# A graph layer on eight cores: contiguous first loads in DRAM, one load issued by ScalarE, 16 instead of 8 warm-up matmuls

## The chip, the cores and the metric

The kernel runs on all 8 cores of one Trainium2 chip. Each core computes 1024 of the 8192 output rows; the cores don't talk to each other. The time is that of the slowest core, in microseconds (us) of the device. Every engine of a core (TensorE = PE, VectorE = DVE, ScalarE = ACT, GpSimd = POOL, SyncE = SP) has its own instruction stream; semaphores order them.

## The reference

With `adj` of 8192 x 8192 float32 (non-negative, sparse) and `x` of 8192 x 128 float32:

```python
pos, neg = (adj > 0).astype(f32), (adj < 0).astype(f32)
node = concat([pos @ x, neg @ x], axis=1) @ node_weight + node_bias   # node_weight: 256 x 128
edge = (adj @ x) @ edge_weight + edge_bias
out  = layernorm(x + relu(node) + edge, axis=-1)                        # eps 1e-5
```

## The kernel before

**Tiling.** A core owns two blocks of 512 output rows (`COLS`). The 8192 nodes that are summed over are cut into 16 units of 512 (`TILES` = 4 tiles of 128). One unit of one block is a matrix of 128 partitions x 2048 float32, 1 MB, and there are 32 of them (`ALL`), numbered g in the order of work: the first six units alternate between the blocks, then the rest of block 0, then the rest of block 1 (`order`, L68). In DRAM each unit lies as `adj[b, u]`, 128 rows of 8 KB. `x` lies as 128 rows of 32 KB (64 tiles of 128 x 128), rolled so that a core's own rows come first.

**Work on one unit.** VectorE makes the mask `raw > 0` (L387). ScalarE rounds `raw` to the precision of TensorE's fast float32 (`adj_hi`, L323), VectorE subtracts (`adj_lo`, L394). TensorE then does 20 matmuls of 128x128 by 128x512: per tile two with the mask (x_hi, x_lo; L528, L529) and three with adj (hi*hi, lo*hi, hi*lo; L539 to L541). `x` is split likewise (L308, L379). ScalarE also sums ReLU(-big * raw) (L314) to learn whether any entry is negative; if none is, the pass over the negative mask (L286 on) is not run. This ReLU for unit g - 2 comes after the rounding of unit g (`NEG_LAG`).

**Loads.** All loads are issued by SP, in one queue. The first five units are cut into pieces (`HEAD` = [4, 2, 2, 2, 2]: unit 0 in four pieces of 256 KB, units 1 to 4 in two of 512 KB; `load_in_pieces`, L250), the others are whole (`load_unit`, L242). `raw` has five buffers (`RAW_RING`), so unit g waits for the split and the ReLU of unit g - 5 (L246, L247). `x` is loaded in a first tile (64 KB), three tiles (192 KB), four tiles (256 KB), all into `x_own`, and seven chunks of 512 KB into `x_stage` (L85 to L87, L240). Weights and biases (L274 to L278) are issued right after unit 5, the biases as a broadcast of one 512-byte row to 128 partitions.

**The start.** SP issues x's first tile, then the first piece of adj, then x's tiles 1 to 3, and so on. ScalarE loads its table and runs a dummy square root (L338), which nothing waits for. TensorE runs 8 matmuls on zeros (`WARM_UP`, L564), then waits for data.

**The end.** Two projections with the weights, bias, ReLU, the residual and the normalisation of each block; that of the second block follows the last unit.

Of the kernel before, what the change touches and what calls it, by code (L numbers as in the profile page):

```python
# [23 lines left out]
F32R = mybir.dt.float32r  # L24
# [17 lines left out]
MIXED = 6  # L42
HEAD = [4, 2, 2, 2, 2]
NEG_LAG = 2
WARM_UP = 8


EVICT_AT, PROJECT_AT, SUM_AT, STATS_AT, SQRT_AT, NORM_AT, STORE_AT = 2, 2, 4, 5, 6, 7, 9
# [3 lines left out]
def adj_resnorm(nc, adj, x, w_node, b_node, w_edge, b_edge, out):  # L52
# [4 lines left out]
    OWN = BLOCKS * COLS // P * F  # L57
    X_WIDE = OWN
    X_UNITS = X_WIDE // (TILES * F)
    X_CHUNKS = x.shape[1] // X_WIDE  # L60
    LAST = BLOCKS - 1
    assert SUBS * F == COLS and BLOCKS == 2 and X_UNITS == 2 and len(HEAD) <= RAW_RING

# [4 lines left out]
    order = [(b, u) for u in range(MIXED) for b in range(BLOCKS)]  # L68
    order += [(b, u) for b in range(BLOCKS) for u in range(MIXED, UNITS)]

    def pieces(g):

        step = TILES // HEAD[g] if g < len(HEAD) else TILES
        return [(t, t + step) for t in range(0, TILES, step)]

    def through(g):

# [4 lines left out]
        return through(g) - len(pieces(g)) + i + 1  # L82


    x_pieces = [(t0 * F, t1 * F) for t0, t1 in ((0, 1), (1, TILES), (TILES, X_WIDE // F))]  # L85
    X_HEAD = len(x_pieces)
    x_pieces += [(k * X_WIDE, (k + 1) * X_WIDE) for k in range(1, X_CHUNKS)]  # L87

    x_first = [(order.index((0, c // (TILES * F))), c // F % TILES) for c, _ in x_pieces]

# [4 lines left out]
    with ExitStack() as stack:  # L95
# [8 lines left out]

        x_own = sbuf("x_own", [P, OWN], F32)
        x_stage = sbuf("x_stage", [P, X_RING, X_WIDE], F32)
        x_hi = sbuf("x_hi", [P, x.shape[1]], F32R)
        x_lo = sbuf("x_lo", [P, x.shape[1]], F32R)
        raw = sbuf("raw", [P, RAW_RING, WIDE], F32)
        adj_hi = sbuf("adj_hi", [P, SPLIT_RING, WIDE], F32R)  # L110
        adj_lo = sbuf("adj_lo", [P, SPLIT_RING, WIDE], F32R)
# [81 lines left out]
        def x_raw(n):  # L193
# [38 lines left out]
        def _(sp):  # L232
            def load_x(n):
                if n < X_HEAD:
                    sp.dma_start(x_raw(n), x[:, slice(*x_pieces[n])]).then_inc(x_head_loaded[n], 16)  # L235
                    return
                if n - X_HEAD >= X_RING:

                    sp.wait_ge(x_lo_ready, n - X_RING + 1)
                sp.dma_start(x_raw(n), x[:, slice(*x_pieces[n])]).then_inc(x_loaded[(n - X_HEAD) % X_RING], 16)  # L240

            def load_unit(g):  # L242
                b, u = order[g]
                if g >= RAW_RING:

                    sp.wait_ge(lo_ready, through(g - RAW_RING))  # L246
                    sp.wait_ge(negatives_added, g - RAW_RING + 1)  # L247
                sp.dma_start(raw[:, g % RAW_RING], adj[b, u]).then_inc(raw_loaded[g % RAW_RING], 16)

            def load_in_pieces(g):  # L250
                b, u = order[g]
                for i, (t0, t1) in enumerate(pieces(g)):
                    if g == 0:
                        for n in x_due(0, i):
                            load_x(n)
                    sp.dma_start(raw[:, g, cols(t0, t1)], adj[b, u, :, cols(t0, t1)]).then_inc(  # L256
                        head_loaded[piece(g, i) - 1], 16)

            def store(b, s0, s1, nth):
                sp.wait_ge(normed_ready, nth)  # L260
                sp.dma_start(out[b, :, s0 * F:s1 * F], normed[:, s0:s1].rearrange("p s f -> p (s f)")).then_inc(stored, 16)

            for g in range(ALL):
# [41 lines left out]
        def _(act):  # L305
# [343 lines left out]
```

## Time and profile before

| | before |
|---|---|
| runs | 175.1, 174.23, 175.29 us; median 175.1 |
| profiled execution | span 172.2 us (core 3; the cores lie from 168.1 to 172.2); no other time is listed for it |
| PE busy | 158.1 us (92%), 698 matmuls |
| DVE, ACT busy | 132.9 and 132.8 us (77% each) |
| DMA | 38.75 MB, mean 225 GB/s |
| chain that ended last | PE 73%, DMA 15%, SP's queue 5% |

The span runs from the first to the last instruction of one profiled execution on its slowest core. The chain is followed back from the last instruction, at each step to what released it. A share is an average over stages with different limits, so it says little of a single stage; for that there are stretches of time and the waits inside them. "SPq" is the time of an instruction that issues a DMA on SP's queue. In a timeline row, the bracket at the end says how long the engine had been idle before the instruction and what ended the idle time.

### The profile page before, as it was taken

The page shows a single profiled execution, that of the slowest core. Times are in us where ns is not written, and L with a number is a line of the kernel's source. Part 1 is how long each engine was busy: PE and PEld are TensorE (multiplying, and loading weights), DVE is VectorE, ACT ScalarE, POOL GpSimd, SP SyncE. Part 2 cuts the span into 40 slices and gives each one's busy share as a digit, 9 for nine tenths or more (in the row PEclk, how much of TensorE's full clock was granted, in tenths as well). Part 3 has the DMA queues.
Part 4 walks back from the last instruction along what each step waited for, and adds up shares of the span by engine and source line. Part 5 has one row for each costly group of instructions (what it writes and reads, how often), then busy time and mean ns, then how long its engine had stood idle before and what let it go on. Part 6 is the DMA issues. An engine that isn't in the chain of part 4 may idle for free.

```text
span 172.2 us, 1893 instructions; the slowest of 8 cores (168.1 to 172.2 us)
## 1 busy us (share of the span) xinstructions
PE 158.1 (92%) x698; PEld 127.5 (74%) x698; DVE 132.9 (77%) x128; ACT 132.8 (77%) x121; POOL 0.3 (0%) x6
## 2 busy tenths in 40 slices
PE   7198999993999999999999999999999999999970
PEld 2075888872777888888888888888888888888860
DVE  1095998824699968999998999899779979983344
ACT  4155979915699959999989999999998189996020
POOL 0000000000000000000000000000000000000000
PEclk9969999999699999999999999999999999999995
DMA  4799997399846999798989977868778633400002
GB/s 68 195 349 306 323 359 163 42 264 335 280 200 229 277 335 312 246 335 306 324 257 321 321 274 259 266 257 257 244 259 270 249 145 118 190 0 0 0 0 70
DMA packets 8219, 38.75 MB, mean 225 GB/s; under 512 B 912, under 2 KB 2064, under 8 KB 4752
## 3 DMA queue, kind: packets, MB, share of 16 engines
q1 hardware_dynamic: 8208, 38.60, 69.3%
q8 instruction: 7, 0.11, 0.3%
q14 instruction: 4, 0.03, 0.1%
HBM read 38.08 MB, written 0.52 MB: 224 GB/s over the span
## 4 chain that ended last, share of the span: by engine, by line
PE 73%; DMA 15%; SPq 5%; issue 2%; DVE 2%; ACT 1%; DVEq 0%
DMA raw<-adj 15%; PE mask_ps L528 14%; PE mask_ps L529 14%; PE edge_ps L539 14%; PE edge_ps L540 14%; PE edge_ps L541 14%; SPq L256 4%; PE edge_out_ps L547 1%; PE node_out_ps L547 1%; DVE mask L387 1%; SPq L235 1%; ACT relu_out L314 0%; PE mask_ps L547 0%; DVE normed L446 0%; SPq L240 0%
## 5 line engine op out<-in xcount | busy, mean ns | idle before, releaser
L394 DVE TENSOR_TENSOR adj_lo<-raw,adj_hi 128x2048 fp32r<-128x2048 f32 (+2 forms) x39 | 74.3, 1906 | 8.5 <-ACT adj_hi L323 7.8
L323 ACT ACTIVATE adj_hi<-raw 128x2048 fp32r<-128x2048 f32 (+2 forms) x39 | 62.4, 1604 | 20.9 <-DMA raw<-adj 19.3
L314 ACT ACTIVATE relu_out<-raw 128x2048 bf16<-128x2048 f32 x32 | 60.6, 1895 | 0.0
L528 PE MATMUL mask_ps<-mask,x_hi 128*128 128x512 f32 x128 | 51.4, 401 | 7.2 <-DVE mask L387 7.2
L387 DVE TENSOR_SCALAR mask<-raw 128x2048 fp32r<-128x2048 f32 (+2 forms) x39 | 40.2, 1030 | 17.2 <-DMA raw<-adj 13.9
L539 PE MATMUL edge_ps<-adj_hi,x_hi 128*128 128x512 f32 (+1 forms) x132 | 51.5, 390 | 0.4 <-DVE adj_lo L394 0.4
L540 PE MATMUL edge_ps<-adj_lo,x_hi 128*128 128x512 f32 (+1 forms) x132 | 51.0, 386 | 0.0
L529 PE MATMUL mask_ps<-mask,x_lo 128*128 128x512 f32 x128 | 51.0, 398 | 0.0
L541 PE MATMUL edge_ps<-adj_hi,x_lo 128*128 128x512 f32 (+1 forms) x132 | 50.8, 385 | 0.0
L528 PEld LDWEIGHTS mask_ps<-mask,x_hi 128*128 128x128 f32 x128 | 24.6, 192 | 13.9 <-issue 8.9
L539 PEld LDWEIGHTS edge_ps<-adj_hi,x_hi 128*128 128x128 f32 x132 | 25.1, 191 | 6.8 <-DVE adj_lo L394 2.0
L541 PEld LDWEIGHTS edge_ps<-adj_hi,x_lo 128*128 128x128 f32 x132 | 25.1, 190 | 5.0
L540 PEld LDWEIGHTS edge_ps<-adj_lo,x_hi 128*128 128x128 f32 x132 | 25.1, 190 | 4.7
L529 PEld LDWEIGHTS mask_ps<-mask,x_lo 128*128 128x128 f32 x128 | 24.8, 193 | 5.0
L379 DVE TENSOR_TENSOR x_lo<-x_stage,x_hi 128x1024 fp32r<-128x1024 f32 x7 | 8.5, 1218 | 0.0
L308 ACT ACTIVATE x_hi<-x_stage 128x1024 fp32r<-128x1024 f32 x7 | 7.3, 1042 | 0.0
L314 ACT ACTIVATION_READ_ACCUMULATOR relu_out<-raw 128x1 f32 x32 | 6.0, 188 | 0.0
L334 ACT ACTIVATE std<-mean_var,eps_sb 128x2 f32<-128x2 f32 (+1 forms) x3 | 0.9, 296 | 6.3 <-DVE mean_var L435 6.3
L326 ACT ACTIVATE edge_support<-edge_ps 128x512 f32<-128x512 f32 x2 | 1.2, 588 | 5.9 <-PE edge_ps L541 5.9
L565 PE MATMUL mask_ps<-warm 128*128 128x512 bf16 x8 | 3.6, 631 | 1.2 <-DVE warm L450 1.2
L565 PEld LDWEIGHTS mask_ps<-warm 128*128 128x128 bf16 x8 | 1.0, 142 | 2.8 <-issue 1.6
L379 DVE TENSOR_TENSOR x_lo<-x_own,x_hi 128x128 fp32r<-128x128 f32 (+2 forms) x3 | 1.5, 510 | 2.0 <-ACT x_hi L308 2.0
(32 smaller groups left out, 27.1 us busy)
## 6 DMA issues: line engine op xcount, KB each, us to landing
raw<-adj SPq DMA_DIRECT2D x27, 1024.0 KB, 6.7
raw<-adj SPq DMA_DIRECT2D x8, 512.0 KB, 11.5
x_stage<-x SPq DMA_DIRECT2D x7, 512.0 KB, 9.5
raw<-adj SPq DMA_DIRECT2D x4, 256.0 KB, 7.2
x_own<-x SPq DMA_DIRECT2D x1, 256.0 KB, 5.9
out<-normed SPq DMA_DIRECT2D x1, 256.0 KB, 2.0
out<-normed SPq DMA_DIRECT2D x2, 128.0 KB, 1.8
x_own<-x SPq DMA_DIRECT2D x1, 192.0 KB, 6.9
```

What stands on the lines that cost most here:

```text
L256: sp.dma_start(raw[:, g, cols(t0, t1)], adj[b, u, :, cols(t0, t1)]).then_inc(head_loaded[piece(g, i) - 1], 16)
L308: act.activation(x_hi[:, slice(*x_pieces[n])], x_raw(n), ACT.Copy).then_inc(x_hi_ready, 1)
L314: act.activation(relu_out[:, g % 2], raw[:, g % RAW_RING], ACT.Relu, scale=NEG_SCALE, accum_out=neg_sums[:, g:g + 1]).then_inc(negatives_a ...
L323: act.activation(adj_hi[:, g % SPLIT_RING, span], raw[:, g % RAW_RING, span], ACT.Copy).then_inc(hi_ready, 1)
L379: dve.tensor_tensor(x_lo[:, span], x_raw(n), x_hi[:, span].bitcast(F32), ALU.subtract).then_inc(x_lo_ready, 1)
L387: dve.tensor_scalar(mask[:, g % MASK_RING, span], raw[:, g % RAW_RING, span], 0.0, None, ALU.is_gt).then_inc(mask_ready, 1)
L394: dve.tensor_tensor(adj_lo[:, g % SPLIT_RING, span], raw[:, g % RAW_RING, span], adj_hi[:, g % SPLIT_RING, span].bitcast(F32), ALU.subtrac ...
L528: pe.matmul(into[:], x_tile(x_hi, u, t), mask_unit[:, cols(t, t + 1)], start=first, stop=False)
L529: mm = pe.matmul(into[:], x_tile(x_lo, u, t), mask_unit[:, cols(t, t + 1)], start=False, stop=last)
L539: pe.matmul(into[:, rows], x_tile(x_hi, u, t), hi, start=first and t == t0, stop=False)
L540: pe.matmul(into[:, rows], x_tile(x_hi, u, t), lo, start=False, stop=False)
L541: mm = pe.matmul(into[:, rows], x_tile(x_lo, u, t), hi, start=False, stop=last and t == t1 - 1)
```

## The change

Three edits.

1. **Layout.** The host packs each of the first five units as its pieces one after the other, each piece contiguous (128 rows of 2 KB or 4 KB with no gap), and `x` as its ten pieces one after the other. The destination in SBUF, the number of transfers and their sizes stay. The whole units (g from 5 on) lie as before. The second pass reads a packed unit back with a rearranged view.
2. **Issue.** The first piece of adj (256 KB) is issued by ScalarE, as its first instruction, ahead of the wait for the constants and of the table load. SP issues x's first tile and goes on with x's tiles 1 to 3.
3. **Warm-up.** 16 instead of 8 matmuls on zeros.

```diff
-WARM_UP = 8
+WARM_UP = 16
+X_PIECES = [P, 3 * P, 4 * P] + [8 * P] * 7
...
+def head_pieces(g):
+    step = TILES // HEAD[g] if g < len(HEAD) else TILES
+    return [(t, t + step) for t in range(0, TILES, step)]
...
+        def x_source(n):
+            c0, c1 = x_pieces[n]
+            return x[c0 * P:c1 * P].rearrange("(p w) -> p w", p=P)
+
+        def adj_source(g, i):
+            b, u = order[g]
+            t0, t1 = pieces(g)[i]
+            return adj[b, u, t0 * COLS * P:t1 * COLS * P].rearrange("(p w) -> p w", p=P)
...
-                    sp.dma_start(x_raw(n), x[:, slice(*x_pieces[n])]).then_inc(x_head_loaded[n], 16)
+                    sp.dma_start(x_raw(n), x_source(n)).then_inc(x_head_loaded[n], 16)
...
-                sp.dma_start(raw[:, g % RAW_RING], adj[b, u]).then_inc(raw_loaded[g % RAW_RING], 16)
+                sp.dma_start(raw[:, g % RAW_RING], adj_source(g, 0)).then_inc(raw_loaded[g % RAW_RING], 16)
...
                 for i, (t0, t1) in enumerate(pieces(g)):
+                    if (g, i) == (0, 0):
+                        continue
                     if g == 0:
                         for n in x_due(0, i):
                             load_x(n)
-                    sp.dma_start(raw[:, g, cols(t0, t1)], adj[b, u, :, cols(t0, t1)]).then_inc(
-                        head_loaded[piece(g, i) - 1], 16)
+                    sp.dma_start(raw[:, g, cols(t0, t1)], adj_source(g, i)).then_inc(head_loaded[piece(g, i) - 1], 16)
...
+            for n in x_due(0, 0):
+                load_x(n)
             for g in range(ALL):
...
+            act.dma_start(raw[:, 0, cols(*pieces(0)[0])], adj_source(0, 0)).then_inc(head_loaded[0], 16)
             act.wait_ge(constants_set, 2)
             act.activation(std[:, 0:1], eps_sb[:], ACT.Sqrt)
...
+        tiled = rows.reshape(blocks, COLS, units, TILES, P).transpose(0, 2, 4, 3, 1)
+        packed = np.empty((blocks, units, P * WIDE), rows.dtype)
+        for g, (b, u) in enumerate(work_order(blocks, units)):
+            packed[b, u] = np.concatenate([tiled[b, u, :, t0:t1].reshape(-1) for t0, t1 in head_pieces(g)])
```

## Rows read from the trace of the kernel before

**Rows 1.** Spans of the cores: us from first to last instruction, mean granted clock.

```profile
core 1: 168.1 us, clock 0.994
...
core 3: 172.2 us, clock 0.970
...
core 7: 171.8 us, clock 0.993
```

**Rows 2.** TensorE's timeline, core 3: start, duration, engine, line, operation [idle before <-releaser].

```profile
48.11 0.39 PE L528 MATMUL mask_ps<-mask,x_hi 128*128 128x512 f32 x1
48.34 0.39 PE L529 MATMUL mask_ps<-mask,x_lo 128*128 128x512 f32 x1
...
49.94 0.50 PE L539 MATMUL edge_ps<-adj_hi,x_hi 128*128 128x512 f32 x1
```

**Rows 3.** The same view, cores 1 and 7 in this order, unit 7.

```profile
45.73 0.50 PE L539 MATMUL edge_ps<-adj_hi,x_hi 128*128 128x512 f32 x1 [0.57 <-DVE adj_lo L394]
...
49.53 0.50 PE L539 MATMUL edge_ps<-adj_hi,x_hi 128*128 128x512 f32 x1 [0.85 <-DVE adj_lo L394]
```

**Rows 4.** Timelines of SP, ScalarE and VectorE, core 3, units 6 and 7.

```profile
27.60 0.33 SPq L248 DMA_DIRECT2D raw<-adj  x1
31.39 19.41 SPq L248 DMA_DIRECT2D raw<-adj  x4
...
40.47 1.91 ACT L323 ACTIVATE adj_hi<-raw 128x2048 fp32r<-128x2048 f32 x1 [5.44 <-DMA raw<-adj]
...
45.64 1.92 ACT L323 ACTIVATE adj_hi<-raw 128x2048 fp32r<-128x2048 f32 x1 [1.37 <-DMA raw<-adj]
...
47.59 2.29 DVE L394 TENSOR_TENSOR adj_lo<-raw,adj_hi 128x2048 fp32r<-128x2048 f32 x1 [0.73 <-ACT adj_hi L323]
```

**Rows 5.** The start, core 3: timelines of SP, ScalarE and TensorE.

```profile
0.73 0.38 SPq L235 DMA_DIRECT2D x_own<-x  x1
1.17 0.42 SPq L256 DMA_DIRECT2D raw<-adj  x1
1.64 0.42 SPq L235 DMA_DIRECT2D x_own<-x  x1
2.10 3.44 SPq L256 DMA_DIRECT2D raw<-adj  x3
...
0.73 1.28 ACT L338 ACT_TABLE_LOAD   x1 [0.73 <-PEq L640]
...
2.67 0.31 ACT L308 ACTIVATE x_hi<-x_own 128x128 fp32r<-128x128 f32 x1 [0.44 <-DMA x_own<-x]
8.05 0.63 ACT L323 ACTIVATE adj_hi<-raw 128x512 fp32r<-128x512 f32 x1 [5.07 <-DMA raw<-adj]
14.48 1.06 ACT L323 ACTIVATE adj_hi<-raw 128x1024 fp32r<-128x1024 f32 x1 [3.33 <-DMA raw<-adj]
...
1.19 3.60 PE L565 MATMUL mask_ps<-warm 128*128 128x512 bf16 x8 [1.19 <-DVE warm L450]
8.62 0.77 PE L528 MATMUL mask_ps<-mask,x_hi 128*128 128x512 f32 x1 [3.84 <-DVE mask L387]
```

**Rows 6.** Stretches of core 3; last three columns: granted clock, DMA share, GB/s.

```profile
2.00:4.50 2.50, 2.50 (x7) 0.76 (x5) 0.29 (x1) 0.52 (x3) 0.00 (x0) 1.00 0.76 99
4.50:8.00 3.50, 0.28 (x1) 0.00 (x0) 0.00 (x0) 0.00 (x0) 0.00 (x0) 1.00 0.74 202
8.00:16.00 8.00, 6.91 (x23) 5.22 (x24) 5.53 (x11) 4.30 (x7) 0.00 (x0) 0.79 0.99 313
16.00:24.00 8.00, 7.64 (x34) 5.98 (x33) 8.00 (x10) 6.62 (x8) 0.00 (x0) 1.00 1.00 334
28.00:34.00 6.00, 6.00 (x29) 4.95 (x28) 4.93 (x5) 6.00 (x6) 0.00 (x0) 1.00 0.40 47
```

**Rows 7.** DMA issues by line: KB each, median us to landing.

```profile
x_own<-x SPq DMA_DIRECT2D x1, 64.0 KB, 1.9
...
b_edge_sb<-b_edge SPq DMA_DIRECT2D x1, 64.0 KB, 12.5
```

More of the change, by code:

```diff
@@ L44, with work_order @@
 NEG_LAG = 2
-WARM_UP = 8
+WARM_UP = 16
+X_PIECES = [P, 3 * P, 4 * P] + [8 * P] * 7
+def work_order(blocks, units):
+    order = [(b, u) for u in range(MIXED) for b in range(blocks)]
+    return order + [(b, u) for b in range(blocks) for u in range(MIXED, units)]
+def head_pieces(g):
+    step = TILES // HEAD[g] if g < len(HEAD) else TILES
+    return [(t, t + step) for t in range(0, TILES, step)]
 EVICT_AT, PROJECT_AT, SUM_AT, STATS_AT, SQRT_AT, NORM_AT, STORE_AT = 2, 2, 4, 5, 6, 7, 9
@@ L59, in adj_resnorm @@
     X_UNITS = X_WIDE // (TILES * F)
-    X_CHUNKS = x.shape[1] // X_WIDE
+    X_TOTAL = x.shape[0] // P
     LAST = BLOCKS - 1
@@ L65, in adj_resnorm @@
     FIRST_DONE = MIXED + UNITS
[L68 to L74, printed above, removed]
+    order = work_order(BLOCKS, UNITS)
+    pieces = head_pieces
     def through(g):
@@ L82, in piece @@
         return through(g) - len(pieces(g)) + i + 1
-    x_pieces = [(t0 * F, t1 * F) for t0, t1 in ((0, 1), (1, TILES), (TILES, X_WIDE // F))]
-    X_HEAD = len(x_pieces)
-    x_pieces += [(k * X_WIDE, (k + 1) * X_WIDE) for k in range(1, X_CHUNKS)]
+    x_ends = np.cumsum([0] + X_PIECES).tolist()
+    x_pieces = list(zip(x_ends[:-1], x_ends[1:]))
+    X_HEAD = x_pieces.index((X_WIDE, 2 * X_WIDE))
+    assert x_ends[-1] == X_TOTAL
     x_first = [(order.index((0, c // (TILES * F))), c // F % TILES) for c, _ in x_pieces]
@@ L106, in adj_resnorm @@
         x_stage = sbuf("x_stage", [P, X_RING, X_WIDE], F32)
-        x_hi = sbuf("x_hi", [P, x.shape[1]], F32R)
-        x_lo = sbuf("x_lo", [P, x.shape[1]], F32R)
+        x_hi = sbuf("x_hi", [P, X_TOTAL], F32R)
+        x_lo = sbuf("x_lo", [P, X_TOTAL], F32R)
         raw = sbuf("raw", [P, RAW_RING, WIDE], F32)
@@ L239, in load_x @@
                     sp.wait_ge(x_lo_ready, n - X_RING + 1)
-                sp.dma_start(x_raw(n), x[:, slice(*x_pieces[n])]).then_inc(x_loaded[(n - X_HEAD) % X_RING], 16)
+                sp.dma_start(x_raw(n), x_source(n)).then_inc(x_loaded[(n - X_HEAD) % X_RING], 16)
             def load_unit(g):
-                b, u = order[g]
                 if g >= RAW_RING:
@@ L247, in load_unit @@
                     sp.wait_ge(negatives_added, g - RAW_RING + 1)
-                sp.dma_start(raw[:, g % RAW_RING], adj[b, u]).then_inc(raw_loaded[g % RAW_RING], 16)
+                sp.dma_start(raw[:, g % RAW_RING], adj_source(g, 0)).then_inc(raw_loaded[g % RAW_RING], 16)
             def load_in_pieces(g):
-                b, u = order[g]
                 for i, (t0, t1) in enumerate(pieces(g)):
+                    if (g, i) == (0, 0):
+                        continue
                     if g == 0:
@@ L291, in _ @@
                         sp.wait_ge(mask_ready, through(g - RAW_RING))
-                    sp.dma_start(raw[:, g % RAW_RING], adj[k // UNITS, k % UNITS]).then_inc(raw_loaded[g % RAW_RING], 16)
+                    before = order.index((k // UNITS, k % UNITS))
+                    n = len(pieces(before))
+                    sp.dma_start(raw[:, g % RAW_RING].rearrange("p (n w) -> p n w", n=n),
+                                 adj[k // UNITS, k % UNITS].rearrange("(n p w) -> p n w", n=n, p=P)).then_inc(
+                        raw_loaded[g % RAW_RING], 16)
                 for n, span in enumerate(again):
@@ L629 @@
         rows = adj[core * own:(core + 1) * own][:, nodes]
+        tiled = rows.reshape(blocks, COLS, units, TILES, P).transpose(0, 2, 4, 3, 1)
+        packed = np.empty((blocks, units, P * WIDE), rows.dtype)
+        for g, (b, u) in enumerate(work_order(blocks, units)):
+            packed[b, u] = np.concatenate([tiled[b, u, :, t0:t1].reshape(-1) for t0, t1 in head_pieces(g)])
+        x_rows = x[nodes].reshape(N // P, P, F).transpose(1, 0, 2).reshape(P, N // P * F)
+        ends = np.cumsum([0] + X_PIECES)
         inputs.append({
-            "adj": np.ascontiguousarray(
-                rows.reshape(blocks, COLS, units, TILES, P).transpose(0, 2, 4, 3, 1)).reshape(blocks, units, P, WIDE),
-            "x": np.ascontiguousarray(x[nodes].reshape(N // P, P, F).transpose(1, 0, 2)).reshape(P, N // P * F),
+            "adj": packed,
+            "x": np.concatenate([x_rows[:, c0:c1].reshape(-1) for c0, c1 in zip(ends[:-1], ends[1:])]),
             "w_node": np.ascontiguousarray(L0_gnn_node_weight),
```

## The prediction

> **What bounds the kernel now.** I read the spans of the cores first [rows 1]: 168.1 to 172.2 us, core 3 the slowest. Then, in TensorE's timeline, the last real idle gap on each core before the closing eviction. On core 7 it ends at 49.53, on core 1 at 45.73 [rows 3]: each time the matmul at L539 that waited for adj_lo of unit 7, the eighth unit. From there to the end of the span it is 171.8 - 49.53 = 122.3 us and 168.1 - 45.73 = 122.4. Core 3 runs the same matmul at 49.94 [rows 2], 122.3 us ahead of its end. So the tail is a constant of about 122.3 us in which TensorE never starves, and a core's time is the moment when unit 7 is split, plus that constant. Whatever the change does must be seen at this moment, which I call T7.
>
> What sets T7 is the data [rows 4]: unit 7 has landed at 45.64, then 1.9 us of ScalarE and 2.3 us of VectorE, 49.94. TensorE has slack there. If nothing starved it, it would need 7 x 20 + 8 = 148 matmuls at 0.23 us (48.11 to 48.34 in [rows 2]), 34.0 us, from 8.62 on, plus 8 x (0.45 - 0.23) = 1.8 us for some eight matmuls at the slow cadence (the warm-ups: 3.60 us for 8, 0.45 each, [rows 5]): 44.4 us, 5.5 before T7. Unit 7's transfer is issued at 31.39 and needs 14 us, unit 6's is issued at 27.60, when the ReLU of unit 1 ends, and is used at 40.47. In the stretches of the DMA queue [rows 6] the reason is plain: 47 GB/s from 28 to 34 us, where the weights and the two broadcast biases pass; the b_edge broadcast lands 12.5 us after its issue [rows 7]. The change doesn't touch that. It is started by the release of raw buffers, though, and these by ScalarE, which early on keeps waiting for pieces (5.07 us before the first at 8.05, 3.33 before the first of unit 1 at 14.48, [rows 5]). So if the first four megabytes come earlier by d, I expect the releases, the bias stretch, T7 and the end to come earlier by about d.
>
> **The change, part by part.**
>
> *ScalarE issues the first adj piece.* SP issues x at 0.73 and the adj piece at 1.17; the next issue is at 1.64 [rows 5]. Without it every later load of SP is issued 0.47 us earlier, and the adj piece leaves at 0.73 instead of 1.17, 0.44 earlier. SP then stands still inside the three issues from 2.10 (3.44 us for three that take 0.42 each), so the engines are the bound behind it; moving the start of a bound chain by 0.44 to 0.47 is worth at most that. On ScalarE the issue comes ahead of the table load (1.28 us from 0.73): that ends at 2.46 instead of 2.01, then comes a square root on one column, and the first x activation runs at 2.67. Cost 0 to 0.2 us, hidden behind the adj piece, which is there only at 8.05. I take a gain of 0.45; the bounds are 0 (the two queues share the engines, so the first piece may be no earlier) and 0.47.
>
> *Contiguous x and adj pieces.* Nothing is added or removed: as many transfers, of the same sizes, with rows of the same length in each partition; only the DRAM side moves, from a pitch of 8 KB (adj pieces) and 32 KB (x) to none. Units 5 to 31 were contiguous before and stay so. The bounds are read from core 3's stretches [rows 6]. From 2.0 to 4.5 us it moves 99 GB/s, from 4.5 to 8.0 us 202, from 8 to 16 us 313, from 16 to 24 us 334. The first two hold 248 + 707 = 955 KB, which at 334 GB/s would take 2.9 us instead of 6.0. So the upper end of the gain is 3.1 us: the slow start would have to be wholly due to the pitch. The lower end of a gain is 0, and for a loss see the rivals. For the pitch speaks that the slow stretch is exactly that of the narrow pieces (x at 32 KB pitch with rows of 0.5 to 2 KB). Against it speaks that the adj pieces of units 1 to 4 have the 8 KB pitch too, and x's second chunk the 32 KB one, and these pass from 8 to 24 us at 313 to 334, the highest rates of these rows. The bulk of the rows is nearest to "the pitch costs nothing"; only the start speaks for it. I take 1.0 us, a third of the upper end.
>
> The Trainium skill speaks against more: DMA: Bandwidth & Descriptors, "Latency and other measured facts", has copies lose rate by row pitch at 2 MiB and above, against 207 GB/s at 512 KiB, far over the 32 KB here. By that rule this part of the sum would be 0. The same section gives HBM access 0.2 us on average and 2 us at high load, which would make the slow start a matter of eight cores starting together. No row here separates the two.
>
> *The seven later x chunks* are contiguous as well. No engine waits for them in this trace beside the DMA's own share; 0.
>
> *Sixteen warm-up matmuls.* The eight take 3.60 us from 1.19 [rows 5]. Eight more take another 3.6 us at that cadence, until 8.4, or 8 x 0.23 = 1.8 us at the faster one, until 6.6. The first real matmul is at 8.62, less the gain in data. If the data gained all of 3.5 us it would be ready at 5.1, and the warm-ups would hold TensorE for 1.5 to 3.3 us. That is inside the 5.5 us of slack. In return the first 8 or so real matmuls, now at half clock (0.79 granted on average from 8 to 16 us, [rows 6]), may run at 0.23 instead of 0.45, 1.8 us of TensorE; also slack, as it is the data that sets T7. Either way 0. What is late next if this cover is gone is TensorE itself, and it would then be worth those 1.8 us.
>
> *The host's packing and the second pass over adj* (L286 on) cost 0: no transfer was issued from L292 in this trace, where the 27 whole units all come from L248.
>
> **The sum.** The profiled execution spans 172.2 us; no time of its own is listed for it. The three runs have a median of 175.1, so 2.9 us lie around the span. New span: 172.2 - 0.45 - 1.0 = 170.75; with the 2.9 us, 173.65. I say 173.7. The slowest of eight cores counts, and T7 is spread over 4.2 us among them, so a gain on one core counts only if all the late ones have it.
>
> **Rivals.**
>
> 1. *The layout brings nothing.* The slow start is that of eight cores beginning at once, and the pitch costs nothing. Then only ScalarE's issue counts, or not even that: 175.1 - 0.45 = 174.65, up to 175.1. For it: the 8 to 24 us stretches. By the rule on row pitch above, this is what happens. Chance 0.26 (174.6 to 176.8 with the spread of runs).
>
> 2. *The pitch is the slow start.* 175.1 - 3.1 - 0.45 = 171.5; from a gain of 1.75 in all on it counts as faster by over 1%. For it: 99 and 202 GB/s against 313. TensorE's slack of 5.5 us covers it. Chance 0.29 (below 172.6).
>
> 3. *Contiguous blocks crowd.* 64 KB of x, or 256 KB of adj, now lie side by side, and sixteen DMA engines of a core read them at the same moment. This trace shows small compact sources going badly: from 28 to 34 us, 47 GB/s while weights and biases pass, 12.5 us for 64 KB of b_edge, whereas x's first 64 KB, at 32 KB pitch, landed in 1.9 us [rows 6, 7]. If the 512 KB of x_own moved at half of the 202 GB/s of their stretch, that would be 512/101 - 512/202 = 2.5 us more, 175.1 + 2.5 - 0.45 = 177.2. It turns the sign once these 512 KB pass below 172 GB/s, and is slower by over 1% below 108. Against it: whole units are contiguous and run well, and the bias rows are the same 512 bytes read 128 times, a far harder case. Chance 0.09.
>
> My forecast, a partial gain between the first two (172.6 to 174.6), has 0.36, the largest share: 1.0 us for the layout is nearer to "nothing" than to "all", as the rows are.
>
> **Chances and range.** Under 1% (1.75 us) a measurement of this kernel can't be told from no change: the three runs alone spread over 1.06 us. Faster by over 1% (below 173.35): rival 2 with 0.29, and a quarter of my own case, 0.09, together 0.38. Within: the rest of my case, 0.27, and rival 1 with 0.26, together 0.53. Slower by over 1% (over 176.85): rival 3 with 0.09. Range: 171.3, the full gain with 0.2 for the spread of the slowest core, to 175.6, no gain with half of the runs' spread; left out are the crowding case and the far ends of rivals 1 and 2, some 0.2 together.
>
> **What would show it.** In the changed kernel's profile: ScalarE's queue issues raw at about 0.73 and SP's second issue is x at 1.17 (step one). The stretch 2.0 to 8.0 us well above 955 KB on core 3, and the first adj activation before 7.5 (step two); if these stay at about 250 + 700 KB and 8.0, rival 1 is right. The warm-ups end between 6.6 and 8.4 and the first real matmuls come 0.23 apart (step three). The 122.3 us from T7 to the end is unchanged on every core. I am wrong in the mechanism if the first pieces come earlier and T7 doesn't, which would mean that the bias stretch grows by what was gained, or if the tail changes.

## The result and the profile after

| | before | after |
|---|---|---|
| median (lowest to highest) | 174.66 us (173.15 to 175.29), 4 runs | 172.46 us (171.22 to 173.72), 4 runs |
| span of the profiled execution | 172.2 us, core 3 | 171.2 us, core 5 |
| spans of the eight cores, mean | 168.1 to 172.2, 170.8 | 165.0 to 171.2, 168.3 |

The median of before is that of the three runs ahead and a fourth, 173.15. The ratio is 0.9868, 95% interval 0.982 to 0.9916: faster by 1.3%, which is 2.3 us where 1.45 had been forecast. In the two profiled executions the mean of the cores fell by 2.5 us, but the slowest core by only 1.0 us. Runs in which the cores of one die (0 to 3, or 4 to 7) are slowed, or that lie over 1.5% above the fastest of their kernel, are left out of every ratio here, which leaves 3 of 11 runs of e6 and 2 of 4 of e11. Two questions follow: where the 2.3 us come from, and whether the slowest core really gains less than the mean.

The page of the kernel after, first its head and its chain:

```profile
span 171.2 us, 1909 instructions; the slowest of 8 cores (165.0 to 171.2 us)
...
PE 159.3 (93%) x706; PEld 128.0 (75%) x706; DVE 133.0 (78%) x128; ACT 132.9 (78%) x121; POOL 0.3 (0%) x6
...
PE 68%; DMA 17%; DVE 3%; SPq 3%; ACT 3%; issue 3%; DVEq 0%; ACTq 0%
```

Eight more matmuls, the warm-ups, and the same work on the other engines. The chain still spends a sixth of the span on the DMA.

**The start.** The timeline of core 5, the slowest, at the beginning (start, duration, engine, line, operation; in brackets the idle time before it and what ended it), the counterpart of [rows 5]:

```profile
0.73 0.85 SPq L255 DMA_DIRECT2D x_own<-x  x2
...
0.73 0.40 ACTq L362 DMA_DIRECT2D raw<-adj  x1
1.16 1.28 ACT L364 ACT_TABLE_LOAD   x1 [1.16 <-PEq L671]
...
3.61 0.31 ACT L333 ACTIVATE x_hi<-x_own 128x128 fp32r<-128x128 f32 x1 [0.96 <-DMA x_own<-x]
3.86 0.63 ACT L348 ACTIVATE adj_hi<-raw 128x512 fp32r<-128x512 f32 x1
...
11.28 1.06 ACT L348 ACTIVATE adj_hi<-raw 128x1024 fp32r<-128x1024 f32 x1 [1.48 <-DMA raw<-adj]
```

Both queues issue at 0.73. The first piece of adj is split at 3.86 instead of 8.05, the first of unit 1 at 11.28 instead of 14.48. x's first tile is used at 3.61 instead of 2.67: it now shares the DMA engines with the adj piece, and nothing needs it before that piece is there. The stretches of the same core (TensorE's, the weight loads', VectorE's, ScalarE's and GpSimd's busy time, the granted clock, the DMA engines' share, GB/s), against [rows 6]:

```profile
2.00:4.50 2.50, 2.50 (x9) 0.99 (x8) 0.47 (x2) 1.53 (x5) 0.00 (x0) 1.00 1.20 209
4.50:8.00 3.50, 3.17 (x15) 1.79 (x13) 1.95 (x5) 1.36 (x3) 0.00 (x0) 1.00 0.89 265
8.00:16.00 8.00, 7.06 (x29) 5.00 (x28) 6.69 (x11) 4.54 (x6) 0.00 (x0) 1.00 1.01 323
...
27.00:31.00 4.00, 4.00 (x19) 3.32 (x18) 3.45 (x4) 4.00 (x4) 0.00 (x0) 1.00 0.76 21
```

From 2 to 8 us it moves 209 x 2.5 + 265 x 3.5 = 1450 KB, where 955 passed before. Over the eight cores the first stretch has 213 GB/s on average (before: 48, and core 3 of the rows was the best of them), the second 242 (184). From 8 us on the rates differ little: 324 where 312 were, from 8 to 16 us. The last of these lines is the next problem: 21 GB/s from 27 to 31 us, while weights and biases pass.

**What became of it.** Units 6 and 7 on ScalarE, then what TensorE does with them, core 5, against [rows 4] and [rows 2]:

```profile
38.30 1.91 ACT L348 ACTIVATE adj_hi<-raw 128x2048 fp32r<-128x2048 f32 x1 [6.05 <-DMA raw<-adj]
...
44.52 1.92 ACT L348 ACTIVATE adj_hi<-raw 128x2048 fp32r<-128x2048 f32 x1 [2.42 <-DMA raw<-adj]
```

```profile
39.68 0.76 PE L554 MATMUL mask_ps<-mask,x_hi 128*128 128x512 f32 x1 [3.92 <-DVE mask L413]
...
48.83 0.50 PE L565 MATMUL edge_ps<-adj_hi,x_hi 128*128 128x512 f32 x1
```

The matmul at 48.83 is the one that the prediction called T7, and 171.2 - 48.83 = 122.4: the tail is the one that was forecast, on this core. T7 came 1.1 us earlier than on core 3 before (49.94).

The table has the means over the eight cores of one profiled execution each: when ScalarE splits the first piece of unit 0, the first of unit 1, the last of unit 3, unit 7, and the mean span.

| | unit 0 | unit 1 | unit 3 | unit 7 | mean span |
|---|---|---|---|---|---|
| before | 7.93 | 14.67 | 23.73 | 44.21 | 170.8 |
| after | 3.95 | 11.6 | 21.07 | 41.48 | 168.3 |
| gain | 3.98 | 3.07 | 2.66 | 2.73 | 2.5 |

About 2.7 us survive the first four megabytes, and on the mean of the cores reach the end nearly whole.

**The slowest core.** That it gained 1.0 us where the mean gained 2.5 is for the most part the draw of two executions. In every execution whose spans are on record the time is 1.7 to 1.9 us above the span of its slowest core. By this the profiled execution of before is one of about 174.0 us (an estimate), 0.7 under its median, and that of the kernel after, 172.98 us, is 0.5 over its own. The experiments e1 and e3 below have more executions. For e1 the slowest core falls from 173.6 us (mean of 13) to 170.6 (mean of 8), the mean of the cores from 171.1 to 167.9: 3.1 and 3.2 us. For e3 (16 and 7 executions) it is 2.0 and 2.8. So the slowest core loses a part of the gain in one of the two, and hardly any in the other.

What such a loss can be is seen in the traces. TensorE now waits 3.92 us ahead of unit 6 on core 5, 3.33 on core 2 and 3.28 on core 0; on core 3 before it was 2.94, on core 7 2.10. The row of core 0, and the split of its unit 7 on VectorE:

```profile
39.69 0.77 PE L554 MATMUL mask_ps<-mask,x_hi 128*128 128x512 f32 x1 [3.28 <-DVE mask L413]
...
47.71 0.39 PE L565 MATMUL edge_ps<-adj_hi,x_hi 128*128 128x512 f32 x1
```

```profile
44.50 2.29 DVE L420 TENSOR_TENSOR adj_lo<-raw,adj_hi 128x2048 fp32r<-128x2048 f32 x1 [0.72 <-ACT adj_hi L348]
```

adj_lo of unit 7 is done at 44.50 + 2.29 = 46.79, yet TensorE takes it at 47.71. The reason stands in the stretches of core 0; the third line is core 2, over the first stretch:

```profile
39.70:43.00 3.30, 3.30 (x8) 2.62 (x9) 2.74 (x2) 2.87 (x4) 0.00 (x0) 0.50 0.98 372
43.00:46.80 3.80, 3.80 (x19) 3.10 (x17) 3.08 (x3) 3.80 (x3) 0.00 (x0) 1.00 0.87 267
...
39.70:43.00 3.30, 2.44 (x10) 1.73 (x11) 2.40 (x2) 2.50 (x4) 0.00 (x0) 1.00 0.95 338
```

After the idle time of 3.28 us the granted clock is 0.50, its lower level of 1.2 GHz, and 8 matmuls pass in 3.30 us; then it is 1.00 again, and 19 pass in 3.80. Core 0 loses 0.9 us to this. Core 5 has the same 0.50 from 39.7 to 43.0, but its unit 7 comes so late (adj_lo is there at 48.77) that it doesn't count. Core 2 kept the full clock after 3.33 us, so the length of the wait alone doesn't decide.

Which cores wait long goes with the bias loads. On cores 0, 2, 5 and 6, where TensorE idles 2.75 to 3.92 us ahead of unit 6, b_edge lands 11.2 to 13.1 us after its issue; on the other four, with 1.4 us or less, 8.8 to 10.3.

### The profile page after: what moved, and what is told of

Same layout as the page of the kernel before. It is cut to its first block, busy times and chain, and to the rows that moved or that the text cites. A ratio compares the mean times of both kernels' runs of the same rounds, so it can differ in the third digit from the quotient of the medians.

```text
span 171.2 us, 1909 instructions; the slowest of 8 cores (165.0 to 171.2 us)
## 1 busy us (share of the span) xinstructions
PE 159.3 (93%) x706; PEld 128.0 (75%) x706; DVE 133.0 (78%) x128; ACT 132.9 (78%) x121; POOL 0.3 (0%) x6
## 4 chain that ended last, share of the span: by engine, by line
PE 68%; DMA 17%; DVE 3%; SPq 3%; ACT 3%; issue 3%; DVEq 0%; ACTq 0%
DMA raw<-adj 17%; PE edge_ps L565 13%; PE edge_ps L566 13%; PE edge_ps L567 13%; PE mask_ps L554 13%; PE mask_ps L555 13%; SPq L276 2%; DVE adj_lo L420 2%; ACT adj_hi L348 2%; PE edge_out_ps L573 1%; PE node_out_ps L573 1%; SPq L255 1%; ACT x_hi L333 1%; PE mask_ps L573 0%; DVE normed L472 0%
## 5 line engine op out<-in xcount | busy, mean ns | idle before, releaser
L413 DVE TENSOR_SCALAR mask<-raw 128x2048 fp32r<-128x2048 f32 (+2 forms) x39 | 40.2, 1032 | 17.0 <-DMA raw<-adj 9.8
L591 PE MATMUL mask_ps<-warm 128*128 128x512 bf16 x16 | 5.0, 479 | 1.2 <-DVE warm L476 1.2
L591 PEld LDWEIGHTS mask_ps<-warm 128*128 128x128 bf16 x16 | 1.8, 120 | 3.8 <-issue 1.8
```

The source lines that it names most:

```text
L413: dve.tensor_scalar(mask[:, g % MASK_RING, span], raw[:, g % RAW_RING, span], 0.0, None, ALU.is_gt).then_inc(mask_ready, 1)
L591: pe.matmul(mask_ps[LAST][:], warm[:, 0:P], warm[:], start=True, stop=True)
```

## The experiments

Each kernel stands against the kernel before on the same chip (e1, e2, e4 and e9 ran on one chip, e3, e5, e6 and e11 on a second, e12 to e15 on a third). Two theories of the gain: the old layout made the slow start, and the contiguous pieces bring the time; or the layout brings little, and the gain is that of the issue on ScalarE and of the warm-ups. Of what is late next: the bias loads hold up the DMA and with it T7, against the bias stretch being hidden or unavoidable. Nothing of the computation is left out in any of them.

### e1_sp_issues: SP issues the first piece of adj again

```diff
-            act.dma_start(raw[:, 0, cols(*pieces(0)[0])], adj_source(0, 0)).then_inc(head_loaded[0], 16)
...
-                    if (g, i) == (0, 0):
-                        continue
```

> The changed kernel with the first adj piece issued by SP again (contiguous layout and 16 warm-ups kept). If the layout carries the gain (theory A), the first adj activation still comes near 4 to 4.5 us, the first piece of unit 1 near 12, and the time stays within 0.5 us of the changed kernel, about 172.5 (ratio 0.985 to 0.990). If ScalarE's own queue carries it (theory B), the first adj activation goes back to about 8, the first piece of unit 1 to 14 to 15, and the time to about 174.5 (0.998 to 1.0).

Measured: 172.81 us (10 runs) against 175.45, ratio 0.9819 (0.9775 to 0.9863). The whole gain is there without ScalarE's issue. Its slowest core, core 3, at the start:

```profile
2.00:4.50 2.50, 2.50 (x7) 0.91 (x6) 0.68 (x2) 0.91 (x4) 0.00 (x0) 1.00 0.91 149
```

```profile
4.11 0.63 ACT L344 ACTIVATE adj_hi<-raw 128x512 fp32r<-128x512 f32 x1 [1.25 <-DMA raw<-adj]
...
11.69 1.06 ACT L344 ACTIVATE adj_hi<-raw 128x1024 fp32r<-128x1024 f32 x1 [1.66 <-DMA raw<-adj]
```

On the mean of the cores the first piece is split at 5.37 instead of 3.95, between the two values expected, and the last piece of unit 3 at 21.53 instead of 21.07. That is 0.46 us, near the predicted term, but four other kernels with the start of the kernel after (e3, e4, e9, e13) have 21.16 to 21.32 there, so 0.2 to 0.5 is what can be said. In the time it can't be found: the mean span is 168.3 in both. The rate from 2.0 to 4.5 us is 110 GB/s on the mean, half of the 213 of the kernel after, and yet the time is as good: what counts is when the units are complete. x's first tile lands in 1.8, 1.8 and 1.9 us here on cores 0, 3 and 5, and in 2.7, 3.4 and 2.9 us in the kernel after: the adj piece issued beside it delays it by about a microsecond.

### e2_old_layout: ScalarE's issue and 16 warm-ups, all data as before

```diff
-            return x[c0 * P:c1 * P].rearrange("(p w) -> p w", p=P)
+            return x[:, c0:c1]
...
-            return adj[b, u, t0 * COLS * P:t1 * COLS * P].rearrange("(p w) -> p w", p=P)
+            return adj[b, u, :, cols(t0, t1)]
```

> The changed kernel with x and adj laid out in DRAM as before (ScalarE's issue and 16 warm-ups kept). Theory A (layout): the start is slow again, first adj activation near 8 us, ratio 0.995 to 1.0, about 174.2. Theory B (queue): first adj activation near 4, unit 1 near 12, ratio 0.985 to 0.990. If both are needed, both this run and the one with SP's issue lie between, 0.990 to 0.995.

Measured: 175.72 us (4 runs, 173.37 to 176.68) against 175.45 (13 runs, 174.44 to 176.75). By the medians the gain is gone; with four runs so far apart a small rest of it can't be excluded. The stretch from 2.0 to 4.5 us on its slowest core, core 2, and its wait for unit 1:

```profile
2.00:4.50 2.50, 2.50 (x8) 0.95 (x7) 0.00 (x0) 0.64 (x2) 0.00 (x0) 1.00 0.96 107
```

```profile
13.69 1.06 ACT L346 ACTIVATE adj_hi<-raw 128x1024 fp32r<-128x1024 f32 x1 [4.14 <-DMA raw<-adj]
```

On the mean of the cores the first piece is split at 7.6, the first of unit 1 at 14.37 and the last of unit 3 at 22.73 us. Set beside the others this weighs the two edits (before has 8 warm-ups, the other three 16):

| layout | first adj piece issued by | 2 to 4.5 us | unit 0 | unit 1 | unit 3 | mean span |
|---|---|---|---|---|---|---|
| old (before) | SP | 48 GB/s | 7.93 | 14.67 | 23.73 | 170.8 |
| old (e2) | ScalarE | 105 | 7.6 | 14.37 | 22.73 | 170.5 |
| contiguous (e1) | SP | 110 | 5.37 | 12.15 | 21.53 | 168.3 |
| contiguous (after) | ScalarE | 213 | 3.95 | 11.6 | 21.07 | 168.3 |

The rate of the first 2.5 us needs both edits. The arrivals and the span need the layout: at unit 3 it brings 2.2 us with SP's issue and 1.7 with ScalarE's, while the issue brings 1.0 and 0.5, of which 0.3 and none are left in the mean span. This settles the first question: the layout carries the gain, and the part of the other two edits is too small for these times.

### e3_warm8: the kernel after with 8 warm-ups

```diff
-WARM_UP = 16
+WARM_UP = 8
```

> The changed kernel with 8 warm-up matmuls. T7 is set by the data in it, so my step says no difference: ratio 0.982 to 0.988, the first eight or so real matmuls 0.43 us apart, and a shorter wait of TensorE before unit 6. Rival: the start is TensorE's as well once the data come early, and the 8 more are worth up to 1.8 us: then the ratio is 0.992 to 0.997.

Measured: 173.16 us (10 runs), ratio 0.9886 (0.9831 to 0.9941) beside 0.9868 (0.982 to 0.9916) for 16: no difference that can be told, though the interval reaches into the rival's band (0.992 to 0.997). In the traces unit 7 is split at 41.57 instead of 41.48, and the mean span is 168.5 instead of 168.3. TensorE's timeline on core 5, first with 8, then the same rows of the kernel after:

```profile
1.19 3.59 PE L591 MATMUL mask_ps<-warm 128*128 128x512 bf16 x8 [1.19 <-DVE warm L476]
4.76 0.77 PE L554 MATMUL mask_ps<-mask,x_hi 128*128 128x512 f32 x1
5.32 0.63 PE L555 MATMUL mask_ps<-mask,x_lo 128*128 128x512 f32 x1
...
7.57 0.47 PE L554 MATMUL mask_ps<-mask,x_hi 128*128 128x512 f32 x1 [0.88 <-DVE mask L413]
```

```profile
1.18 4.95 PE L591 MATMUL mask_ps<-warm 128*128 128x512 bf16 x16 [1.18 <-DVE warm L476]
5.78 0.58 PE L554 MATMUL mask_ps<-mask,x_hi 128*128 128x512 f32 x1
6.20 0.39 PE L555 MATMUL mask_ps<-mask,x_lo 128*128 128x512 f32 x1
6.43 0.40 PE L565 MATMUL edge_ps<-adj_hi,x_hi 128*128 128x512 f32 x1
...
7.62 0.47 PE L554 MATMUL mask_ps<-mask,x_hi 128*128 128x512 f32 x1 [0.33 <-DVE mask L413]
```

With 8 the first tile starts a microsecond earlier and its first two matmuls are slower; both kernels then wait for the next mask and go on at 7.6. The data hides the warm-ups either way.

### e5_old_x and e6_old_adj: only x, or only adj, at the old pitch

The edits are the two halves of e2: e5 has x's rows 32 KB apart, e6 the pieces of adj 8 KB apart.

> The changed kernel with only x back at the 32 KB pitch (adj pieces contiguous, ScalarE's issue, 16 warm-ups). If x's pitch is what makes the start slow (A1), core rates from 2.0 to 4.5 us fall from about 210 to about 100 GB/s or less, the first piece of unit 1 lands at 14 to 15 instead of 11.3 to 12.0, and the time is about that of the old layout (ratio 0.995 to 1.0). If the adj pieces' 8 KB pitch is (A2), nothing changes against the changed kernel: unit 1 near 11.6, ratio 0.980 to 0.988.

> The changed kernel with only the adj pieces back at the 8 KB pitch (x contiguous, ScalarE's issue, 16 warm-ups). A1 (x): unit 1 near 11.6 us, ratio 0.980 to 0.988. A2 (adj): slow start, unit 1 at 14 to 15, ratio 0.995 to 1.0. If both pitches share the loss, this run and the one with x's pitch lie near 0.990 to 0.993 each.

Measured, e5: 173.95 us (10 runs), ratio 0.9906 (0.9861 to 0.9951), between the two bands that were expected: a part of the gain goes with x. e6: median 174.83 of 11 runs, 171.55 to 176.27, in two groups, against 175.79 for before. Its ratio of 0.9799 (0.9722 to 0.9876) rests on the lowest three, so its time stays undecided, and the profiled execution is used for the start alone. The start of both is clear. The stretch from 2.0 to 4.5 us on core 6, first e5, then e6:

```profile
2.00:4.50 2.50, 2.50 (x8) 0.95 (x7) 0.31 (x2) 1.37 (x4) 0.00 (x0) 1.00 0.99 242
```

```profile
2.00:4.50 2.50, 2.50 (x7) 0.91 (x6) 0.00 (x0) 0.64 (x2) 0.00 (x0) 1.00 0.59 49
```

The means over the cores, one profiled execution each:

| x | adj | 2 to 4.5 us | unit 0 | unit 1 | unit 3 |
|---|---|---|---|---|---|
| pitched | pitched (e2) | 105 GB/s | 7.6 | 14.37 | 22.73 |
| contiguous | pitched (e6) | 83 | 7.75 | 13.78 | 22.5 |
| pitched | contiguous (e5) | 241 | 4.34 | 12.53 | 21.66 |
| contiguous | contiguous (after) | 213 | 3.95 | 11.6 | 21.07 |

adj's pitch of 8 KB makes the slow start: making adj alone contiguous brings 1.84 us at unit 1 and 1.07 at unit 3, x alone 0.59 and 0.23, both 2.77 and 1.66. x's pitch shows later: from 8 to 16 us the cores move 305 GB/s on the mean in e5 and 324 in e6 and in the kernel after.

In e5 the early gain was not carried through as in the kernel after: against before it is 2.07 us at unit 3 and 0.83 at unit 7, and 1.7 in the mean of the cores over its ten runs. From unit 3 to unit 7 lies the bias stretch, and there one execution differs from the next.

### e4_late_bias: weights and biases behind unit 9 instead of unit 5

```diff
-BIAS_AT = 12
+BIAS_AT = 16
...
-                if g == RAW_RING:
+                if g == 9:
```

> The changed kernel with the five loads of weights and biases issued behind unit 9 instead of unit 5, and the bias of x added at unit 16 instead of 12. If the slow stretch (18 GB/s from 27 to 31 us) is those loads and sets the moment T7 at which unit 7 is split (theory C), T7 becomes TensorE's: about 6.5 + 148 x 0.23 + 1 to 2 of stalls = 42 to 43 on every core instead of 42.7 to 48.9, and the time is 122.3 + 42.5 + 2.9 = about 167.7 (ratio 0.955 to 0.965). Rival: the slow stretch is the release of raw buffers, which comes too late; then it stays and the time stays near 172.4 (0.985 to 0.990).

Measured: 168.72 us (4 runs), ratio 0.9623 (0.9549 to 0.9697); spans 164.4 to 166.6. Unit 7 is split 3.8 us earlier than in the kernel after (37.66 on the mean), and there is no idle time of TensorE from 25 to 70 us on cores 0, 2 and 5. So the loads at this place held back T7.

### e9_rep_bias: same place, but the biases lie as 128 copies in DRAM

```diff
-                    sp.dma_start(b_edge_sb[:], b_edge.partition_broadcast(P)).then_inc(weights_loaded, 16)
+                    sp.dma_start(b_edge_sb[:], b_edge).then_inc(weights_loaded, 16)
...
-            "b_edge": np.ascontiguousarray(L0_gnn_edge_bias),
+            "b_edge": np.tile(np.asarray(L0_gnn_edge_bias), (P, 1)),
```

(and the same for `b_node`)

> The changed kernel, but the two biases lie in DRAM as 128 copies of the row (64 KB each), so that the loads at the same place read 128 different rows instead of one row 128 times. If the one row read by all DMA engines is the cause (C1), the stretch from 26 to 31 us moves over 200 GB/s on all cores, b_edge lands in about 6 us as w_edge does, and the time falls to about 168 (0.955 to 0.970). If it is the five transfers of 512-byte rows as such (C2), the stretch stays and the time is about 172.4 (0.985 to 0.990).

Measured: 169.19 us (4 runs), ratio 0.967 (0.9602 to 0.9738); spans 164.1 to 165.6, 1.5 us apart instead of 6.2. The DMA issues (KB each, us from issue to landing), core 5, first the kernel after, then e9:

```profile
b_node_sb<-b_node SPq DMA_DIRECT2D x1, 64.0 KB, 10.1
b_edge_sb<-b_edge SPq DMA_DIRECT2D x1, 64.0 KB, 13.1
```

```profile
b_node_sb<-b_node SPq DMA_DIRECT2D x1, 64.0 KB, 6.1
b_edge_sb<-b_edge SPq DMA_DIRECT2D x1, 64.0 KB, 6.5
```

Over the eight cores b_edge takes 8.8 to 13.1 us in the kernel after and 6.4 to 6.9 in e9.

The stretch of e9 in which core 5 of the kernel after moved 21 GB/s, first on core 1, its slowest, then on core 5:

```profile
27.00:31.00 4.00, 4.00 (x19) 3.13 (x18) 3.87 (x4) 4.00 (x4) 0.00 (x0) 1.00 0.90 194
```

```profile
27.00:31.00 4.00, 4.00 (x20) 3.30 (x19) 3.45 (x5) 4.00 (x4) 0.00 (x0) 1.00 1.02 357
```

The other cores of e9 lie between 159 and 360 GB/s, so not all are over the 200 that were expected. The bytes, the issues and their place are the same; only the source differs, 128 rows instead of one row read 128 times. So the repeated reading of one row is the cause of the stretch that the prediction saw in [rows 6, 7] and took as given. TensorE's timelines have no idle gap from 15 us to the closing part on any core: the bound is now TensorE itself. The three weight loads and the place are unchanged, so by themselves they don't make the stretch. The place has a part all the same, as e4 escapes it with the single row still in use, see the last section.

### e12_before_rep: the kernel before, with the copied biases alone

> The kernel before, with nothing changed but the biases as 128 copies in DRAM. If the one row read 128 times is worth about 3.5 us by itself (C1; 0.967 against 0.982 to 0.987 on top of the change), and the slow start about 2.5 us beside it, the ratio is 0.978 to 0.985, with the start as slow as in the kernel before and no stretch under 150 GB/s from 28 to 34 us. If the bias stretch only matters once the start is fast, the ratio is 0.99 to 1.0.

Measured: 172.16 us (4 runs) against 175.27, ratio 0.9807 (0.9756 to 0.9857). Core 5, its slowest (170.9 us), at the start and in the bias stretch:

```profile
2.00:4.50 2.50, 2.50 (x7) 0.76 (x5) 0.29 (x1) 0.52 (x3) 0.00 (x0) 1.00 0.53 21
27.00:31.00 4.00, 4.00 (x19) 3.31 (x18) 4.00 (x5) 4.00 (x5) 0.00 (x0) 1.00 0.79 277
```

The slow start is that of before (50 GB/s on the mean from 2.0 to 4.5 us), and the bias stretch is gone. The two cures are about additive: 1.9% here and 1.3% for the change make 3.2%, and e9, which has both, has 3.3%. Here TensorE is the bound, and the faster start is worth as much as before: from e12 to e9 the mean span falls from 168.2 to 164.6 (one execution each, on two chips).

### e13_rep_late: copied biases and the late place

> The changed kernel with the biases as 128 copies and all five loads of weights and biases behind unit 9. Each edit alone gave 0.967 and 0.962. Both are cures of the same stretch, so together they should give no more: 0.960 to 0.967, about 168.5, TensorE without a wait over 1 us after unit 1 has come. If each cures something of its own, 0.945 to 0.955.

Measured: 167.23 us (4 runs) against 175.27, ratio 0.9564 (0.9489 to 0.9639), the lowest of all, and between the two bands that were expected. It can't be told from e4 or e9 alone by their intervals; the two remove the same stretch. TensorE's waits on core 3, its slowest (165.7 us; in total, times, longest):

```profile
PE mask_ps L554 <- DVE mask L413: 1.9, 1, 1.9
PE mask_ps L591 <- DVE warm L476: 1.2, 1, 1.2
```

Against before it is 4.4% faster, and by the two ratios (0.9564 / 0.9868) 3% faster than the kernel after.

### e14_rep_old_x, e15_rep_old_adj, e11_rep_warm8: the three parts again, without the bias stretch

With the bias stretch gone, TensorE is the bound, and the parts of the start could be weighed without it. e14 is e9 with x at the old pitch, e15 is e9 with adj at the old pitch, e11 is e9 with 8 warm-ups.

> The changed kernel with the biases as 128 copies in DRAM, and only x back at the 32 KB pitch. A2 (adj): the start stays fast, 230 to 250 GB/s from 2.0 to 4.5 us, ratio 0.965 to 0.972 (unit 1 up to 1 us later in two of eight cores). A1 (x): 0.978 to 0.987.

> The changed kernel with the biases as 128 copies in DRAM (169.2 us, ratio 0.967), and only the adj pieces back at the 8 KB pitch. The bias stretch, which blurs T7, is gone here, so the layouts can be told apart. If adj's pitch makes the start slow (A2, which the traces of the two half-layouts favour: 45 to 125 GB/s from 2.0 to 4.5 us with adj's pitch, 232 to 250 with x's), the first adj activation is at 6.6 to 8.8 us, unit 1 at 12.3 to 15.3, and the ratio is 0.978 to 0.987 (2 to 3 us worse). If x's pitch is the cause (A1), 0.965 to 0.970.

> The changed kernel with the biases as 128 copies in DRAM and 8 warm-up matmuls, against the same with 16 (169.2 us, ratio 0.967). There TensorE hardly waits after 14 us, so the slow cadence at the start can no longer hide: 8 to 9 matmuls x 0.20 = 1.6 to 1.8 us, less the 1 us and more that 16 warm-ups delay the first real matmul and the waits for unit 1: ratio 0.970 to 0.977. If warm-ups are worth nothing here either, 0.967.

| | median us (4 runs) | ratio | 95% | mean span | 2 to 4.5 us |
|---|---|---|---|---|---|
| e9 | 169.19 | 0.967 | 0.9602 to 0.9738 | 164.6 | 210 GB/s |
| e14, x pitched | 169.85 | 0.9697 | 0.9638 to 0.9755 | 167.0 | 223 |
| e15, adj pitched | 170.40 | 0.9733 | 0.9697 to 0.9769 | 166.6 | 87 |
| e11, 8 warm-ups | 170.66 | 0.9633 | 0.9521 to 0.9745 | - | - |

All the intervals overlap that of e9, so no part's share of the time is settled. The ratios of e15 and e11 lie outside every band that was expected for them (0.978 to 0.987 or 0.965 to 0.970 for e15, 0.970 to 0.977 or 0.967 for e11). e11 has the highest median and the lowest ratio, on two runs and another chip, which says how little such differences carry (no profile of it is used). What shows again is where the start comes from: the last piece of unit 3 is split at 21.6 us in e14 and 22.5 in e15, as in e5 and e6, and at 21.2 in e9. Still the mean span of e14 is no shorter than that of e15, so the start alone doesn't order them. Core 2 of e15:

```profile
2.00:4.50 2.50, 2.50 (x7) 0.91 (x6) 0.00 (x0) 0.64 (x2) 0.00 (x0) 1.00 0.71 56
```

```profile
7.22 0.31 ACT L331 ACTIVATE x_hi<-x_own 128x128 fp32r<-128x128 f32 x1 [4.56 <-DMA x_own<-x]
8.12 0.63 ACT L346 ACTIVATE adj_hi<-raw 128x512 fp32r<-128x512 f32 x1 [0.59 <-DMA raw<-adj]
```

Here x's first tile is 64 KB and contiguous, and it is still there only at 7.2, while in e9, with the adj piece beside it contiguous as well, it is split at 3.7 on the mean: the pitched piece of adj, in flight at the same time, holds up what passes beside it.

## Why the prediction came out as it did

**What bounds the kernel: held.** The data of unit 7 sets T7 and the tail is constant, nearly: on the mean, from the split of unit 7 to the end, 126.6 us before and 126.8 after. The early gain was carried through nearly one to one (2.66 us at unit 3, 2.73 at unit 7, 2.5 in the mean span), as the first part said; e5 shows that a single execution can lose over 1 us of it on the way.

**The forecast itself.** The 172.46 us lie inside the range, but not where most of the chances were: below 172.6, the band of rival 2 (0.29), and faster by over 1%, which had 0.38 against 0.53 for no more than 1%. The sum had the right terms and one of them too small.

**The 2.9 us around the span: misread, without harm.** They set the median of three runs against the span of an execution that is none of them. The distance is 1.7 to 1.9 us in every execution on record. As the same 175.1 is the start of the sum either way, the forecast doesn't change.

**ScalarE's issue, 0.45 us: right in the arrivals, not to be found in the time.** e1 has unit 3 later by 0.46 (0.2 to 0.5, with the kernels that share the start) and the same mean span. Inside its own bounds (0 to 0.47) the lower end was nearer in the time. With the old layout the issue is worth 1.0 us at unit 3 (e2 against before), over the upper bound, in one execution; 0.3 of it is left in the mean span. The cost on ScalarE was put at 0 to 0.2; in fact its first activation of x moved by 0.9 us (2.67 to 3.61), since x's tile has to share the engines. It was hidden, as said, behind the adj piece. The Trainium skill, DMA: Bandwidth & Descriptors, "Issuing engines are not separate DMA queues", has transfers started by different engines interleave on the same 16 DMA engines and saves only issue time by that; x's tile at 1.8 us in e1 and 3.4 in the kernel after agrees.

**The layout, 1.0 us: the term that was mis-sized.** The whole change measured 2.3 us (1.5 to 3.1 by the interval), and the layout carries it: e1, without ScalarE's issue, has 1.8%, 3.2 us (2.4 to 3.9), and in the arrivals at unit 3 the layout is worth 1.7 to 2.2. That is about twice my value, between it and the upper end of 3.1. The step that failed is "the bulk of the rows is nearest to 'the pitch costs nothing'". I had taken the pieces of units 1 to 4, which have the 8 KB pitch too and pass at 313 to 334 GB/s from 8 us on, as the nearest rows. They were not: from 8 us on the same pitch costs little (324 GB/s in e6 as in the kernel after), in the first 8 us much. The rows for the disputed stretch were in the trace, and I read one core of them: core 3 with 99 GB/s was the best of eight, the mean was 48, and three cores had 17 to 19. A start that bad, and differing fivefold between cores with the same transfers, was a reason to go nearer to the upper end. Rival 2, which gave 171.5, had the mechanism; it was too large because the rate from 2 to 8 us rose to 213 and 242 GB/s and not to 334, and a part of that rise is ScalarE's issue (e1: 110 and 271). The Trainium skill's row on pitch (the same page, "Latency and other measured facts": 207 GB/s at a pitch of 512 KiB, 164 at 2 MiB) would have had 0 here by my reading, and against it e5 and e6 measured 241 and 83 GB/s with adj contiguous or 8 KB apart. The measurement decides: a pitch far below those of that row cost half of the rate or more, for the first microseconds.

**Why a pitch matters only at the start is not settled.** That eight cores begin at once is no cause by itself, as they also do so in the kernel after and move 213 GB/s on the mean. It can still be a condition for it. No kernel here varied the pitch itself, or started the cores apart.

**The warm-ups, 0 us: nothing speaks against it** (e3). On core 5 they ended at 6.13 and not between 6.6 and 8.4: sixteen took 4.95 us where eight slow and eight fast ones would need 3.6 + 1.8 = 5.4, so fewer than eight ran at the slow cadence. The first two real matmuls came 0.42 apart (5.78, 6.20), the next 0.23 (6.43), and that brought nothing, as TensorE waits for the next mask anyway.

**Crowding, rival 3: wrong.** Contiguous pieces ran faster, not slower. What it pointed to as evidence, the 12.5 us of b_edge, was real and had another cause, the single row that is read 128 times.

**What I left out.** I had named TensorE's slack, but no price for its clock after it has waited. The price was in the trace. On core 3 before, where [rows 2] begin later, TensorE idled 2.94 us before unit 6, and then eight matmuls came 0.43 us apart instead of 0.23:

```profile
41.84 0.47 PE L528 MATMUL mask_ps<-mask,x_hi 128*128 128x512 f32 x1 [2.94 <-DVE mask L387]
42.15 0.43 PE L529 MATMUL mask_ps<-mask,x_lo 128*128 128x512 f32 x1
42.38 0.63 PE L528 MATMUL mask_ps<-mask,x_hi 128*128 128x512 f32 x1
42.81 0.63 PE L529 MATMUL mask_ps<-mask,x_lo 128*128 128x512 f32 x1
```

From there it ran without a gap and came to the matmul of T7 just when adj_lo was done (47.59 + 2.29 = 49.88, [rows 4]). The 5.5 us of slack are what it would have had without the wait ahead of unit 6; at T7 itself core 3 had none left. In the kernel after the bias stretch stays as long as it was, TensorE meets it 2.5 us earlier with less work behind it, and its idle time ahead of unit 6 grew to 2.75 to 3.92 us on cores 0, 2, 5 and 6; on three of them, not on core 2, the granted clock then falls. In e1 the slowest core, core 3, paid for it: TensorE idle for 3.97 us before 40.18, and 124.1 us from the data of unit 7 to the end, 1.8 more than the constant tail. In the time of all cores together it is small, 0.2 us by the two means above.

## What to carry to other kernels

Read the first microseconds on every core, as one may be five times better than the next. Lay the pieces that the kernel starts on contiguous in DRAM; here those of adj, the larger ones, brought more than those of x. Expect the gain at the start to reach the end if what follows is a wait for data that moves with it, as in the kernel after, or TensorE without idle time, as from e12 to e9. Judge a start by when the units are complete and not by the rate of its first microseconds: e1 has half the rate of the kernel after there, and the same time. A vector that every partition needs may be better stored as 128 copies, or loaded where nothing urgent is behind it, than broadcast from one row: here that was worth 1.9% by itself and 2% on top of the change under study. And if the slack of an engine is given as cover, ask whether waiting that long also costs it its clock.

## What the runs showed of the hardware

- One 512-byte row read by 128 partitions, twice, took 10.1 and 13.1 us to land on core 5, which moved 21 GB/s for 4 us meanwhile; with 128 copies of the row it was 6.1 and 6.5 us and 357 GB/s (159 to 360 over the cores). In e4, where the same broadcast is issued at 38.1 to 40.2 us, it landed in 6.5 and 7.0 us on core 5 and in 7.6 and 9.9 on core 0, so its cost depends on when it is issued; on what there is not settled.
- Eight cores that start on adj rows of 2 KB, 8 KB apart, and on x rows 32 KB apart moved 48 GB/s each from 2 to 4.5 us with all loads from one queue (before) and 105 with one from ScalarE (e2); on contiguous pieces 110 (e1) and 213. A pitched transfer also delayed a contiguous one that passed beside it: x's first 64 KB are used at 7.22 in e15 (core 2), at 3.61 in the kernel after (core 5).
- TensorE kept its clock of 2.4 GHz through idle times of 2.10 us (core 7 before) and 3.33 us (core 2 after), and ran at 1.2 GHz after 3.28 and 3.92 us (cores 0 and 5 after, granted clock 0.50 in the next 3.3 us). After 2.94 us (core 3 before) the first two matmuls were still fast; from 41.9 to 45.0 the mean grant was 0.57. So nearly the same wait ends either way. That it can end in a slower clock was nowhere in my sum, and it took 0.9 us from core 0.
